# Products that nothing reads in TensorE's waits through the head of a routed-expert kernel, and router weights with a signal of their own

### What is the reference?

```python
xn = _layernorm(x)
s = _L0_attn_ref(xn, ...)        # layernorm again, in_w, conv over 7 steps and a scan, mix_w, out_w
g = _silu(_L0_ffn_ref(xn, Wr, Wg, Wu, Wd))
x = x + s * g

def _L0_ffn_ref(x, Wr, Wg, Wu, Wd):
    logits = flat_x @ Wr                                  # 8 experts
    top_vals, top_idx = jax.lax.top_k(logits, 2)
    rw = softmax(top_vals)
    combine = sum(rw[..., None] * one_hot(top_idx, 8), axis=1)
    g = einsum('nc,ech->neh', flat_x, Wg)                 # hidden size 512
    u = einsum('nc,ech->neh', flat_x, Wu)
    eo = einsum('neh,ehc->nec', silu(g) * u, Wd) * DEPTH_SCALE
    return einsum('ne,nec->nc', combine, eo)
```

### What was edited?

The router weights are loaded right behind the first piece of `x`, and signal a semaphore of their own, for which TensorE waits ahead of the first router product. The wait for the other eight parameters moves from the start of TensorE's work to `bias_product`. VectorE fills a row of `chl` with ones, and TensorE multiplies that row by itself, 128 x 128 by 128 x 512, 26 times at its start, 3 times behind the first turn, 4 times behind each batch's router products in `logits_of`, and 6 times at the end of the head. The results go to a bank that no one reads then.

```diff
+        s_rw = sem("router_weights_loaded")
+        s_warm = sem("warming_rows")
...
-            for n in range(4):
+            load_x(0)
+            sp.dma_start(route_w[:, :], w_route).then_inc(s_rw, 16)
+            for n in range(1, 4):
                 load_x(n)
-            for dst, src in ((route_w[:, :], w_route),
-                             (gamma_c, gamma.rearrange("(p a) -> p a", a=1)),
+            for dst, src in ((gamma_c, gamma.rearrange("(p a) -> p a", a=1)),
...
             link(V.memset(ones_f, 1.0))
+            V.tensor_copy(chl[:, 0, 0, :], ones_f.to_broadcast([P, T])).then_inc(s_warm, 1)
...
             def route_logits(b):
                 pe.wait_ge(s_xte, b + 1)
+                if b == 0:
+                    pe.wait_ge(s_rw, 16)
...
+            def keep_warm(n, bank=UP):
+                for _ in range(n):
+                    mm(banks[bank][:, :], chl[:, 0, 0, 0:P], chl[:, 0, 0, :], start=True, stop=True)
+
+            pe.wait_ge(s_warm, 1)
+            keep_warm(26, MA)
             pe.wait_ge(s_const, 2)
-            pe.wait_ge(s_params, 16 * 9)
 
             def bias_product():
                 pe.wait_ge(s_mixraw, 48)
+                pe.wait_ge(s_params, 16 * 8)
...
                     if b + 1 < B:
                         turn(b + 1)
                     route_logits(b)
+                    keep_warm(4, MA if b <= B0[1] else UP)
 
             turn(0)
+            keep_warm(3, MA)
             logits_of(0, B0[1] - 1)
...
             logits_of(B0[2] + 1, B)
+            keep_warm(6)
```

More of the change, by code:

```diff
@@ L572, in _ @@
             pool.wait_ge(s_mixraw, 16 * 3)
-            pool.wait_ge(s_params, 16 * 9)
+            pool.wait_ge(s_params, 16 * 8)
             step(nc.gpsimd.tensor_scalar(out=inw_scaled, in0=inw_raw, scalar1=gamma_c,
@@ L723, in _ @@
             keep_turned(2)
-            act.wait_ge(s_params, 16 * 9)
+            act.wait_ge(s_params, 16 * 8)
             act.activation(decay_c, ld_c, ACT.Sigmoid).then_inc(s_dec, 1)
@@ L1224, in mixer_constants @@
                 step = Linked(dve, s_prep)
-                dve.wait_ge(s_params, 16 * 9)
+                dve.wait_ge(s_params, 16 * 8)
                 dve.wait_ge(s_bmm, 1)
```

### What does the profiler show before the change?

The page is one execution under the profiler, slowest core; times in us unless marked ns, Lnnn a source line. Parts: engine busy times, 40 slices in busy tenths (PEclk is TensorE's granted clock), DMA queues, the critical chain, the costliest instruction groups (busy, mean ns, idle before and its releaser), DMA issues.

```text
span 623.6 us, 13947 instructions
## 1 busy us (share of the span) xinstructions
PE 566.3 (91%) x3477; PEld 490.3 (79%) x3478; DVE 509.6 (82%) x1155; ACT 390.9 (63%) x874; POOL 370.2 (59%) x336
## 2 busy tenths in 40 slices
PE   0976999999999999999999999999999999989850
PEld 0876788887888788878888888888889898878740
DVE  7779788888888888888877878787878799998825
ACT  2877567666666666656667666666666676746422
POOL 2377678777778777887775434243434346575850
PEclk9999999999999999999999999999999999999995
DMA  8991321212222212222221111111111424454546
GB/s 189 328 284 54 81 71 58 65 55 65 62 66 59 69 51 71 59 65 67 71 57 44 37 35 38 35 35 34 34 34 35 170 74 140 126 162 139 155 145 202
DMA packets 66642, 56.43 MB, mean 90 GB/s; under 512 B 10032, under 2 KB 57520, under 8 KB 66592
## 3 DMA queue, kind: packets, MB, share of 16 engines
q1 hardware_dynamic: 57920, 37.69, 22.4%
q0 software_dynamic: 8672, 18.13, 8.7%
HBM read 33.00 MB, written 22.78 MB: 89 GB/s over the span
## 4 chain that ended last, share of the span: by engine, by line
PE 59%; DVE 14%; POOL 9%; issue 9%; ACT 4%; DMA 2%; SPq 2%; POOLq 0%; DVEq 0%; ACTq 0%
PE bank L1664 12%; PE bank L1475 11%; PE bank L1477 10%; PE bank L1476 10%; PE bank L1654 6%; POOL y_tok L635 4%; PE bank L1593 4%; DVE acc_gates L1291 3%; POOL y L644 3%; POOL y L651 2%; DVE work L1429 2%; ACT xn L682 2%; PE bank L1623 2%; PE bank L1493 1%; DVE vpad L1298 1%
## 5 line engine op out<-in xcount | busy, mean ns | idle before, releaser
L635 POOL DMA_INDIRECT y_tok<-work,to_row x135 | 157.4, 1166 | 142.4 <-ACT work L839 117.4
L597 POOL DMA_INDIRECT sorted_x<-xn,rows x128 | 139.9, 1093 | 49.7 <-issue 37.5
L1291 DVE SCALAR_TENSOR_TENSOR acc_gates<-vpad,params,acc_gates 128x512 f32<-128x512 f32 (+1 forms) x192 | 163.8, 853 | 1.1
L1664 PE MATMUL bank<-dn_w,hid_t 128*128 x1080 | 143.0, 275 | 0.7 <-ACT work L839 0.7
L1664 PEld LDWEIGHTS bank<-dn_w,hid_t 128*128 128x128 f32 x1080 | 131.2, 192 | 1.2 <-issue 0.9
L1475 PE MATMUL bank<-gu_w,xhl 128*128 x270 | 121.4, 450 | 6.4 <-DVE work L1429 4.5
L872 ACT ACTIVATE hid_t<-bank 128x512 f32<-128x512 f32 x135 | 80.4, 596 | 70.4 <-PE bank L1654 69.8
L1477 PE MATMUL bank<-gu_w,xhl 128*128 x270 | 107.2, 397 | 0.0
L1476 PE MATMUL bank<-gu_w,xhl 128*128 x270 | 107.1, 397 | 0.0
L1429 DVE TENSOR_TENSOR work<-work,bank 128x512 f32<-128x512 f32 x135 | 92.3, 683 | 16.2 <-ACT work L865 7.6
L865 ACT ACTIVATE work<-bank 128x512 f32<-128x512 f32 x135 | 80.5, 596 | 13.5 <-PE bank L1477 9.6
(11 more groups left out here) (164 smaller groups left out, 897.0 us busy)
## 6 DMA issues: line engine op xcount, KB each, us to landing
work<-sorted_x SPq DMA_DIRECT2D x135, 66.5 KB, 2.0
y<-y_tok SPq DMA_DIRECT2D x12, 512.0 KB, 5.8
xn<-in_L_attn_x_dram SPq DMA_DIRECT2D x8, 512.0 KB, 6.8
y<-in_L_attn_x_dram SPq DMA_DIRECT2D x16, 256.0 KB, 3.5
out_dram<-y SPq DMA_DIRECT2D x12, 256.0 KB, 2.4
y_tok<-work,to_row POOLq DMA_INDIRECT x135
gu_w<-in_L_ffn_Wg_dram SPq DMA_DIRECT2D x8, 256.0 KB, 7.0
gu_w<-in_L_ffn_Wu_dram SPq DMA_DIRECT2D x8, 256.0 KB, 6.6
```

What stands on the lines that cost most here:

```text
L597: pool.indirect_dma_start(sorted_x, bass.IndirectOffsetOnAxis(ap=rows[:, k, t:t + 1], axis=0), records[:, t, :], None).then_inc(s_sc[b % 2 ...
L635: pool.indirect_dma_start(y_tok, bass.IndirectOffsetOnAxis(ap=to_row[:, t:t + 1], axis=0), y_ring[:, t % RING * D:(t % RING + 1) * D], Non ...
L1291: V.scalar_tensor_tensor(out=a, in0=vpad[:, c, k:k + T], scalar=dww_c[:, c * K + k:c * K + k + 1], in1=a, op0=ALU.mult, op1=ALU.add).then_ ...
L1664: last = mm(banks[YP][:, 0:D], hid_t[:, par, n * P:(n + 1) * P], dn_w[:, bass.ds(w + n * D, D)], start=(n == 0), stop=(n == HB - 1))
```

### How long did it take before?

| | before |
|---|---|
| time, median of 3 runs | 625.63 us (624.2 to 625.81) |
| the profiled execution: time, span | 625.36 us, 623.6 us |
| TensorE (PE) busy | 566.3 us, 91% of the span |
| VectorE (DVE) busy | 509.6 us, 82% |
| ScalarE (ACT) busy | 390.9 us, 63% |
| GpSimd (POOL) busy | 370.2 us, 59% |
| TensorE busy in 8 to 16, 36 to 40 and 50 to 55 us | 1.40, 1.11 and 0.88 us |
| TensorE busy in 120 to 620 us | 473.35 us |

### What was expected?

VectorE was taken to limit the first 76 us. Gains of 1.5 + 0.8 + 0.7 = 3.0 us at its three waits and 1.5 us at the first expert products gave 625.6 - 4.5 = 621.1 us, range 617.5 to 624.8.

### What happened to the run time?

New time over old: 1.0176, so slower.

The changed kernel takes 636.51 us, median of four runs (633.53 to 638.58), against 625.61 us (624.2 to 625.81): a ratio of 1.0176, with a 95% interval of 1.014 to 1.0213. It is 10.9 us slower, where 4.5 us less were forecast. The profiled execution took 636.57 us, its span 634.8 us.

What follows compares the result with a forecast made beforehand.

Steps and rivals of the forecast that it cites:

- Price of the fillers: TensorE in the head: at the higher clock, eight router products take about 0.9 us for 1.72, four fillers 0.9 us.
- VectorE's waits for TensorE at the first and the second count: Head, VectorE's second and third waits (1.57, 2.57 us): faster turn and router group plus earlier ScalarE gain 0.8 + 0.7 us.
- Between the last batches: End of head: no loss counted between batches; VectorE taken as the limit, waiting for TensorE only three times, 5.67 us.
- The fourteen fillers behind the last batches: End of head, on TensorE: they eat what TensorE gains there, so no gain or loss is counted.
- VectorE's wait for the first logits: Start of head: with the earlier start the logits are ready by 20 us, so VectorE's first wait, 1.53 us, goes.
- First expert products: Behind the head: first dozen run at 0.24 us for 0.43, 2.1 us, of which VectorE's table work leaves about 1.5.
- A shift of the head carries to the end: Behind the head TensorE is busy 91% of the span, so the 4.5 us shift carries to the end.
- The way to the other side: Clock falls in head's idle stretches; fillers at 0.43 us each cost 1.7 us per count, some 5 at end: 630; slower 0.08.

### Why was the prediction wrong?

The forecast was 621 us, by 4.5 us faster; the kernel took 636.51, 10.9 us slower. The main cause: four products that nothing reads, the fillers, stand behind the router products of 14 of the 16 batches, on TensorE's path, and most of them run at 1.2 GHz, the level to which the clock fell in TensorE's waits and at which it stayed from 25 to 48 us and from 59 to 82 us. With these 56 fillers left out, and everything else of the change kept, the kernel took 626.37 us against 636.51 with them.

Point by point, in the order in which the prediction argued:

- **Price of the fillers: the step that failed.** The prediction took eight router products at 0.9 us and four fillers at 0.9 us, that is, the higher clock throughout the head. In the trace after, eight of the fourteen groups of four took 2.05 us each and the router products beside them 1.71, and a ninth group ran with the six of the end, ten products in 4.01 us; only between 17 and 24 us and between 48 and 54 us were they 1.17 and 0.96 us. The clock was up after the 26 products of the start, and fell in the wait of 3.8 us that followed. From 30 to 40 us TensorE was busy for all of 10 us and was granted 0.50.
- **VectorE's waits for TensorE at the first and the second count.** The prediction held that each count would come earlier, even with four fillers ahead of it, and that ScalarE's earlier start would add as much: 1.5 us gained on the two. The copy behind the first count came at 29.98 us for 27.63: the transposes ahead of it were 0.65 us late (25.12 for 24.47), as ScalarE started later and not earlier, and the four fillers held TensorE for 1.86 us. The copy behind the second count came at 47.49 for 43.28. The choice of experts for the second stage, which waited for no one before, waited 2.57 us.
- **Between the last batches: a term that the sum lacked.** The prediction had VectorE as the limit of the whole head and counted only VectorE's waits. In the kernel before, the chain that ended last runs on ScalarE from 54.7 to 64.7 us and then mostly on TensorE until 76 us. TensorE waits for ScalarE at batches 14 and 15 there, and the four batches 12 to 15 are turned within 8.65 us. With turn, router products and fillers at the low clock a batch takes 4.3 us of TensorE, and ScalarE waits for it: 12.86 us, 4.21 more. At the high clock a batch with four fillers takes 2.26 us (measured near 50 us), less than the 2.5 to 3.2 us at which ScalarE let the batches follow one another before; that it would have cost nothing here is an estimate from these numbers, as no run had it. The fourteen fillers behind the last batches were said to eat only what TensorE gains there; from the turn of batch 15 to the first expert tile it took 10.11 us for 5.07, since that stretch ran almost wholly at 1.2 GHz. With all fillers behind batch 7 left out, the time was 629.43 us for 636.51: 7.1 us lie behind that batch.
- **VectorE's wait for the first logits.** They were to be ready by 20 us, which would free its 1.53 us. The wait did go (0.26 us are left), but the last of these router products ended at 22.4 us, and the first choice starts at 22.54 us as before (22.51). The forecast held the moved load to be free. VectorE waited 1.63 us for the second piece of `x`, which it had not done before, and ScalarE began at 12.63 us for 11.18, which took back what the lifted wait for the parameters gave. Without any filler, with the moved load and waits kept, the kernel took 625.05 us against 625.33, a ratio of 1.0001 (0.999 to 1.0012): what the lifted wait gave and what the later piece took cancel.
- **First expert products.** Expected at 1.5 us gained, and right in kind and size: the delay falls from 13.61 us at the first tile to 11.69 us at the first down products, 1.9 us. It is paid for with 5.0 us just ahead.
- **A shift of the head carries to the end.** Right: 11.69 us at 90 us, 11.75 us at TensorE's last group. The 91% given as its reason is the share of the whole span; from 120 to 620 us it is 473.35 of 500 us, 95%.
- **The way to the other side** that the prediction named is what happened: the clock falls in the waits, and fillers are paid for at 0.43 us each. It had the counts and the end of the head, at 1.7 us twice and 5 us, and lacked the 4.2 us between batches 12 and 15. Its costs make 625.6 + 3.4 + 5.0 = 634.0; the 630 us that it gave leave 4 us of gains open that it does not name. It had a chance of 0.08.

The evidence for the price was in the trace before. TensorE worked from 27 to 35.8 us without a gap, on transposes and router products, and eight router products took 1.71 us at the beginning of that stretch and sixteen took 3.42 us at its end, the price of the low clock; the prediction set fillers into such stretches and priced them at the high clock from the start. From TensorE's timeline in the kernel before:

```profile
32.42 3.42 PE L1493 MATMUL bank<-route_w,vpad 128*128 128x8 f32 x16
```

There the clock rose only at 76 us, when 512-column products had run for 4.6 us.

A kernel with twelve fillers behind each batch in place of four tells the clock from the count. With them the clock stayed at 2.4 GHz behind 54 us, a batch took 4.07 us, less than the 4.32 us of a batch with four at 1.2 GHz, and 112 products more cost only 6.1 us (642.58 us). At 0.43 us each they would have made 48 us of TensorE's time. The Trainium skill, "TensorE: Matmul & The Clock Gate", Part 1, "Wait — 56ns, not 53.3ns?", gives start-to-start times of 426.7 ns and 215.7 ns for 512 columns at the two clocks. In the chain that ended last, in the kernel before and in the changed one, 512-column products take 0.43 us and 0.23 to 0.24 us, in agreement at the lower and a little above at the higher clock.

### What carries over to other kernels?

Price a product that only keeps TensorE busy at the clock that it will find, not at the one that it is to bring: here nine of the fourteen groups of four ran at the low clock, and the fourteen cost 10 us. Compare the lengthened work per batch with the pace of the engine that feeds it (4.3 us against 2.5 to 3.2 us for the last batches here), and put such products only where the trace shows TensorE idle and nothing due behind them. A small load moved ahead of a large one is not free if the large one was just in time.

### What did the runs show of the hardware?

- **The same work ran at either level.** Batches with four fillers took 2.26 us each at a granted clock of 1.00 near 50 us, and 4.3 us each at 0.50 from 60 to 79 us. The clock came back once among such groups, at 48 us, behind 23 us of TensorE without a gap at 0.50. With twelve fillers to a batch, 4.1 us each, it stood at 1.00 from 54 to 90 us.
- **Waits of about 1 us went with a fall.** With four fillers to a batch, TensorE waited 1.14 us, worked 0.66 us and waited 0.88 us, and the granted clock fell from 1.00 to 0.50 between 24 and 25 us. With twelve it fell to 0.50 between 46 and 47 us, behind waits of the same lengths, and the next twelve fillers took 5.29 us for 3.0.
- **A full granted clock on the page can be wrong.** The page before shows the full clock through the head, and a mean of 0.985. But its 512-column products took 0.43 us until 75.9 us, as in the kernel with the groups of four left out, whose windows show 0.50 from 15 to 77 us and whose mean is 0.933. In the kernel without any filler the mean is 0.985 again. Until the first change of the clock the row seems to show 1.00 whatever it is; the durations of products of a known size tell the level. The lower mean of the changed kernel (0.944) is thus no loss of clock against the kernel before.
- **A 4 KB load between two of 512 KB.** In all five kernels with the router weights behind the first piece of `x`, VectorE waited 1.2 to 1.8 us for the second piece, and in the kernel before not at all. VectorE's own new work, the copy of 1.09 us that fills `chl`, did not delay it: its statistics start at 4.71 us for 4.73 before. The load of 4 KB held the queue that issues the loads for 0.57 us, and the second piece was issued behind it, at 1.88 us. No run here puts that load back alone.
